# Field tiles of four fields over 32 partitions, each used with a state and with its exchanged halves

## The diff under test

A field tile now holds four fields, each over 32 partitions, so a block has 8 tiles (2 MB) instead of 16 (4 MB). Every tile is used twice in a layer: by one item with h as it stands (two copies of its 64 rows), and by an item four places later with a second arrangement of h, in which the two 32-row halves are exchanged in each copy; the weights are laid out to match on the host. `h0` and `h1` no longer have a bank of PSUM each: one bank holds the straight arrangement, one the turned one, and both layers use them in turn. ScalarE writes the turned arrangement in four evictions of 32 partitions for each layer. The fields placed for the first two items of block 0, their selection matrices and their eight matmuls go; four instead of two filling matmuls stand in that place. The evictions of the kept halves y0 and y1 move to other places of ScalarE's list, and TensorE's first part of the top layer is spread over three places of the last block.

```diff
 PAIRS = KT // 2
+QUAD = 32
+QUADS = P // QUAD
+TILES = FIELDS // QUADS
+MATES = TILES // 2
+LOADS = 2
 SHIFTS = FIELDS // 2
...
 ACT_H0 = (12, 13)
-ACT_Y0 = 15
+ACT_Y0 = 5
+ACT_TURN = (-1, -1, 0, 1)
+ACT_Y1 = 10
 DVE_SQ = 5
 DVE_Z0 = (6, 7)
 DVE_SUM2 = 7
@@ -97,8 +104,8 @@
 PE_LAYER0 = 7
 GATHER_AT = (4, 5, 5, 6, 7, 7, 8, 8)
 WARM = 8
-WARM_GAP = 2
-PE_TOP1 = 7
+WARM_GAP = 4
+PE_TOP1 = {7: (0, 1), 13: (2,)}
 
 SEL_AT, SEL_WIDE = 8, FIELDS + SHIFTS
...
         x4 = sb("x4", [P, TOK])
-        xrep = sb("xrep", [P, 2, KT, TOK])
+        xrep = sb("xrep", [P, 2, TILES, TOK])
         z0 = sb("z0", [P, KT0 - 1, TOK])
...
         acc0, acc1, acc2 = psum[:, 0, :], psum[:, 1, :], psum[:, 2, :]
-        h0, h1 = psum[:, 3, :], psum[:, 4, :]
+        h_same, h_turned = psum[:, 3, :], psum[:, 4, :]
...
         spread_hi, spread_lo = z_hi[:, 1, 0, :], z_hi[:, 1, 1, :]
-        select_rep = z_hi[:, 3, 0, :].rearrange("p (k m) -> p k m", m=P)
-        rep_placed = [psum[:, 1:3, :], psum[:, 6:8, :]]
-        h0_rows = y2[:, :]
         emb_hi, emb_lo = z_hi[:, 2, 0, 0:WIDE], z_hi[:, 2, 0, WIDE:2 * WIDE]
 
 
-        top1_acc = [psum[:, bank, 0:CORE_ROWS] for bank in (0, 3, 5, 1)]
+        top1_acc = [psum[:, bank, 0:CORE_ROWS] for bank in (0, 5, 1, 3)]
         top2_acc = [psum[:, bank, 0:CORE_ROWS] for bank in (4, 6)]
         top3_acc = psum[0:1, 7, 0:CORE_ROWS]
 
...
         x4_ready, zsq_ready, z0_ready = sem("x4_ready"), sem("zsq_ready"), sem("z0_ready")
-        rep_loaded = [[sem(f"rep_loaded_{turn}_{g}") for g in range(KT // 4)] for turn in range(2)]
...
         l0_done = sem("l0_done")
-        h0_ready, h1_ready = sem("h0_ready"), sem("h1_ready")
+        h0_ready, h0_turned = sem("h0_ready"), sem("h0_turned")
+        h1_ready, h1_turned = sem("h1_ready"), sem("h1_turned")
...
             def load_rep(n, g):
 
-                runs = {} if n else {"max_dma_last_dim": 2048}
+                tiles = TILES // LOADS
                 if n >= 2:
-                    sp.wait_ge(z_ready, items_until(n - 2, ITEMS.index((2, 2 * g + 1))))
-                for half in range(2):
-                    first = half * KT + 4 * g
-                    fields = x_rows[n, first:first + 4, :].rearrange("(o k) t -> o (k t)", o=1)
-                    sp.dma_start(xrep[half * HALF:(half + 1) * HALF, n % 2, 4 * g:4 * g + 4, :]
+                    sp.wait_ge(z_ready, items_until(n - 2, ITEMS.index((2, MATES + (g + 1) * tiles // 2 - 1))))
+                for q in range(QUADS):
+                    first = q * TILES + g * tiles
+                    fields = x_rows[n, first:first + tiles, :].rearrange("(o k) t -> o (k t)", o=1)
+                    sp.dma_start(xrep[q * QUAD:(q + 1) * QUAD, n % 2, g * tiles:(g + 1) * tiles, :]
                                  .rearrange("p k t -> p (k t)"),
-                                 fields.broadcast_to([HALF, 4 * TOK]), **runs).then_inc(rep_loaded[n % 2][g], 16)
+                                 fields.broadcast_to([QUAD, tiles * TOK])).then_inc(rep_loaded[n % 2][g], 16)
 
             sp.dma_start(ids_sb[:, :, :], index).then_inc(ids_loaded, 16)
             store_x(0)
             sp.wait_ge(x_stored[0], 16)
-            load_rep(0, 1)
-            load_rep(0, 2)
+            for g in range(LOADS):
+                load_rep(0, g)
...
             load_z0(1)
-            load_rep(0, 0)
 
             sp.wait_ge(w_lo_ready, 2)
...
                 load_z0(n)
-                for g in range(KT // 4):
+                for g in range(LOADS):
                     load_rep(n, g)
             load_top()
...
-            def place_group():
-
-                pe.wait_ge(z0_ready, KT0 - 1)
-                for p, pair in enumerate(rep_placed):
-                    for m in range(2):
-                        s = select_rep[:, 2 * p + m, :]
-                        pe.matmul(pair[:, m, :], s, spread_hi, start=True, stop=False)
-                        mm = pe.matmul(pair[:, m, :], s, spread_lo, start=False, stop=True)
-                    mm.then_inc(group_placed, 1)
-
...
             def layer0(n):
                 if n:
 
+                    pe.wait_ge(y0_ready, n)
                     pe.wait_ge(z0_ready, KT0 - 2 + 2 * n)
...
-            def top1_kept():
-
-                pe.wait_ge(top_loaded, 16 * 8)
-
-                pe.wait_ge(y01_summed, BLOCKS - 1)
-                pe.wait_ge(y0_ready, BLOCKS)
-                pe.wait_ge(z_ready, items_until(STEPS - 1, L1_END))
-                for m, acc in enumerate(top1_acc):
-                    cols = bass.ts(m, P)
-                    if acc is top1_acc[-1]:
-                        pe.wait_ge(y1_ready, BLOCKS)
-                    pe.matmul(acc, wt1_sb[0:DENSE, 2, cols], dense_sb[:, :], start=True, stop=False)
-                    pe.matmul(acc[:, 0:EARLY], wt1_sb[:, 0, cols], cin01[:, 0:EARLY], start=False, stop=False)
+            def top1_kept(m):
+
+                if m == 0:
+                    pe.wait_ge(top_loaded, 16 * 8)
+                    pe.wait_ge(y01_summed, BLOCKS - 1)
+                    pe.wait_ge(y0_ready, BLOCKS)
+                if m == 2:
+                    pe.wait_ge(y1_ready, BLOCKS)
+                if m == 3:
+                    pe.wait_ge(z_ready, items_until(STEPS - 1, ITEMS.index((2, MATES - 1))))
+                cols = bass.ts(m, P)
+                pe.matmul(top1_acc[m], wt1_sb[0:DENSE, 2, cols], dense_sb[:, :], start=True, stop=False)
+                pe.matmul(top1_acc[m][:, 0:EARLY], wt1_sb[:, 0, cols], cin01[:, 0:EARLY], start=False, stop=False)
 
...
                 pe.matmul(acc0, w0_sb[:, 0, :], w0_sb[:, 0:4, :].rearrange("p k c -> p (k c)"), start=True, stop=True)
             place_fields()
             layer0(0)
-            place_group()
             for _ in range(WARM_GAP):
 
-                pe.matmul(h1, w0_sb[:, 0, :], w0_sb[:, 0:4, :].rearrange("p k c -> p (k c)"), start=True, stop=True)
+                pe.matmul(acc2, w0_sb[:, 0, :], w0_sb[:, 0:4, :].rearrange("p k c -> p (k c)"), start=True, stop=True)
             pe.wait_ge(w_whole_loaded, 16)
             pe.wait_ge(w_hi_ready, 2)
...
-                        act.wait_ge(z_ready, items_until(n - 1, L1_END))
-                    relu(h0[HALF:P, :], acc0[HALF:P, :], bias_sb[HALF:P, 1:2])
+                        act.wait_ge(z_ready, items_until(n - 1, ITEMS.index((2, MATES - 1))))
+                    relu(h_same[HALF:P, :], acc0[HALF:P, :], bias_sb[HALF:P, 1:2])
                 else:
-                    relu(h0[0:HALF, :], acc0[HALF:P, :], bias_sb[HALF:P, 1:2]).then_inc(h0_ready, 1)
+                    relu(h_same[0:HALF, :], acc0[HALF:P, :], bias_sb[HALF:P, 1:2]).then_inc(h0_ready, 1)
+
+            def turn_h0(n, q):
+
+                if n and q == 0:
+                    act.wait_ge(z_ready, items_until(n - 1, L2_END))
+                rows = slice(HALF, HALF + QUAD) if q % 2 else slice(HALF + QUAD, P)
+                relu(h_turned[q * QUAD:(q + 1) * QUAD, :], acc0[rows, :], bias_sb[rows, 1:2]).then_inc(h0_turned, 1)
 
...
             def begin_layer0():
 
-                act.wait_ge(l0_done, 1)
-                relu(h0_rows[HALF:P, :], acc0[HALF:P, :], bias_sb[HALF:P, 1:2])
-                relu(h0_rows[0:HALF, :], acc0[HALF:P, :], bias_sb[HALF:P, 1:2]).then_inc(h0_rows_ready, 1)
-                act.wait_ge(h0_rows_ready, 1)
-                act.activation(h0, h0_rows, ACT.Copy).then_inc(h0_ready, 1)
-                end_y0(0)
+                end_h0(0, 0)
+                end_h0(0, 1)
 
             def end_layer1(n):
 
                 layer_done(act, n, 1)
-                if n:
-                    act.wait_ge(z_ready, items_until(n - 1, L2_END))
-                relu(h1[0:HALF, :], acc1[0:HALF, :], bias_sb[0:HALF, 3:4])
-                relu(h1[HALF:P, :], acc1[0:HALF, :], bias_sb[0:HALF, 3:4]).then_inc(h1_ready, 1)
+                act.wait_ge(z_ready, items_until(n, L1_END))
+                relu(h_same[0:HALF, :], acc1[0:HALF, :], bias_sb[0:HALF, 3:4])
+                relu(h_same[HALF:P, :], acc1[0:HALF, :], bias_sb[0:HALF, 3:4]).then_inc(h1_ready, 1)
+                for q in range(QUADS):
+                    rows = slice(0, QUAD) if q % 2 else slice(QUAD, HALF)
+                    relu(h_turned[q * QUAD:(q + 1) * QUAD, :], acc1[rows, :], bias_sb[rows, 3:4]).then_inc(h1_turned, 1)
+
+            def end_y1(n):
+
                 relu(y01[HALF:P, n % 2, :], acc1[HALF:P, :], bias_sb[HALF:P, 2:3]).then_inc(y1_ready, 1)
 
...
                                   ap=[first.ap[0], [1, FIELDS], [SHIFTS // PER, PER]])
                 copied = act.activation(select[:, 1 + j, :].rearrange("p (f i) -> p f i", i=PER), shifted, ACT.Copy)
-            for k in range(4):
-                first = bias_sb[:, SEL_AT + k:SEL_AT + k + 1]
-                halves = bass.AP(tensor=first.tensor, offset=first.offset, ap=[first.ap[0], [KT, 2], [0, HALF]])
```

(56 more changed lines are left out.)

## The computation

```python
# e: (2048, 32, 16), gathered from 32 tables by ids
x0 = h = e
for i in range(3):                       # CROSS_SIZES = [128, 128, 128]
    G = h.shape[1]                       # 32, then 64, then 64
    z = (x0[:, :, None, :] * h[:, None, :, :]).reshape(B, 32 * G, 16)
    y = relu(einsum('oc,bce->boe', W[i], z) + b[i])
    if i != 2:
        x_keep, h = y[:, :64], y[:, 64:] # half is kept, half goes on
    else:
        x_keep = y
    xs.append(x_keep)
c = sum(concatenate(xs, axis=1), axis=2)             # (2048, 256)
m = relu(concatenate([c, dense_ctx], 1) @ W_top1 + b_top1)
m = relu(m @ W_top2 + b_top2)
out = m @ W_top3
```

## Baseline

| | |
|---|---|
| time, median of 3 runs | 292.68 us (290.92 to 308.74) |
| profiled execution | 291.0 us; span of its slowest core 289.1 us |
| spans of the 8 cores | 279.2 to 289.1 us |
| TensorE busy | 260.9 us (90%) |
| VectorE busy | 223.2 us (77%) |
| GpSimd busy | 215.5 us (75%) |
| ScalarE busy | 160.2 us (55%) |
| DMA | 48.09 MB, mean 166 GB/s |
| field tiles | 64 transfers of 512 KB, median 18.2 us from issue to landing |
| mean granted TensorE clock of the slowest core | 0.965 |

### Its profile

The page is one execution under the profiler, slowest core; times in us unless marked ns, Lnnn a source line. Parts: engine busy times, 40 slices in busy tenths (PEclk is TensorE's granted clock), DMA queues, the critical chain, the costliest instruction groups (busy, mean ns, idle before and its releaser), DMA issues.

```text
span 289.1 us, 2730 instructions; the slowest of 8 cores (279.2 to 289.1 us)
## 1 busy us (share of the span) xinstructions
PE 260.9 (90%) x866; PEld 162.5 (56%) x866; DVE 223.2 (77%) x210; ACT 160.2 (55%) x198; POOL 215.5 (75%) x133
## 2 busy tenths in 40 slices
PE   0999916999759999999999999999999999999997
PEld 0445603457445676567656755675567556755764
DVE  0357617599296999899989998999899989949520
ACT  4246421487226883688278827872787377627213
POOL 4776983099972998899889988998899349924800
PEclk9999985999979999999999999999999999996899
DMA  6849299996699859967995899489957999100000
GB/s 153 240 83 203 60 212 244 227 222 152 143 231 220 193 167 244 231 143 210 230 223 124 229 228 231 102 226 220 214 122 210 220 220 242 29 0 0 1 0 2
DMA packets 17697, 48.09 MB, mean 166 GB/s; under 512 B 3377, under 2 KB 9090, under 8 KB 14098
## 3 DMA queue, kind: packets, MB, share of 16 engines
q1 hardware_dynamic: 12850, 44.66, 66.9%
q10 hardware_dynamic: 2784, 2.72, 3.5%
q0 software_dynamic: 2048, 0.53, 2.0%
HBM read 47.14 MB, written 0.75 MB: 166 GB/s over the span
## 4 chain that ended last, share of the span: by engine, by line
POOL 42%; PE 27%; issue 23%; DVE 4%; ACT 2%; DMA 2%; ACTq 0%; POOLq 0%; DVEq 0%
POOL z_lo_P L364 28%; POOL emb L353 14%; PE psum L438 5%; PE psum L455 4%; PE psum L444 4%; PE psum L504 4%; PE psum L445 3%; DMA xrep<-w0b 2%; DVE z_cut L733 2%; PE psum L420 1%; PE psum L490 1%; PE psum L470 1%; PE psum L471 1%; ACT y L531 1%; DVE psum L733 1%
## 5 line engine op out<-in xcount | busy, mean ns | idle before, releaser
L364 POOL TENSOR_TENSOR z_lo_P<-z_cut,z_hi 128x1024 fp32r<-128x1024 f32 x64 | 151.8, 2400 | 37.5 <-ACT z_hi L602 37.3
L444 PE MATMUL psum<-z_hi,w_hi 128*128 128x512 f32 x192 | 82.4, 429 | 15.0 <-ACT z_hi L602 10.0
L602 ACT ACTIVATE z_hi<-z_cut 128x1024 fp32r<-128x1024 f32 x64 | 67.8, 1059 | 32.1 <-DVE z_cut L733 22.1
L445 PE MATMUL psum<-z_hi,w_lo 128*128 128x512 f32 x192 | 77.0, 401 | 0.0
L353 POOL DMA_INDIRECT emb<-table,index_sb x64 | 63.2, 988 | 17.7 <-issue 17.1
L733 DVE TENSOR_TENSOR z_cut<-xrep,psum 128x1024 f32<-128x1024 f32 x62 | 74.0, 1214 | 0.9 <-DMA xrep<-x_rows 0.9
L438 PE MATMUL psum<-z_whole,w_full 128*128 128x512 f32 x128 | 63.2, 618 | 0.4 <-issue 0.4
L444 PEld LDWEIGHTS psum<-z_hi,w_hi 128*128 128x128 f32 x192 | 36.9, 192 | 34.6 <-ACT z_hi L602 18.8
L733 DVE TENSOR_TENSOR z_whole<-xrep,psum 128x1024 f32<-128x1024 f32 x32 | 38.9, 1215 | 16.6 <-ACT psum L531 13.5
L455 PE MATMUL psum<-z_lo_P,w_hi 128*128 128x512 f32 x128 | 48.3, 459 | 2.6 <-POOL z_lo_P L364 2.5
L733 DVE TENSOR_TENSOR psum<-xrep,psum 128x1024 f32<-128x1024 f32 x32 | 39.2, 1224 | 4.4 <-DMA xrep<-x_rows 4.0
(11 more groups left out here) (62 smaller groups left out, 124.6 us busy)
## 6 DMA issues: line engine op xcount, KB each, us to landing
xrep<-x_rows SPq DMA_DIRECT2D x64, 512.0 KB, 18.2
z<-x_rows SPq DMA_DIRECT2D x14, 512.0 KB
x<-x_rows SPq DMA_DIRECT2D x7, 256.0 KB, 3.6
xrep<-w_cut ACTq DMA_DIRECT2D x2, 768.0 KB
emb<-table,index_sb POOLq DMA_INDIRECT x64
w_full<-w_whole ACTq DMA_DIRECT2D x1, 512.0 KB
x_rows<-emb SPq DMA_DIRECT2D x8, 64.0 KB, 1.5
wt_sb<-wt SPq DMA_DIRECT2D x2, 256.0 KB, 20.0
```

Of the source, the lines that this page charges most:

```text
L364: pool.tensor_tensor(z_lo["P"][:, slot(b, it, "P", LOW_RING["P"]), :, :], z_cut[:, slot(b, it, "P", CUT_RING), :, :], z_hi[:, slot(b, it, ...
L444: pe.matmul(acc, w_hi[:, w, m, :], z_hi[:, z, m, :], start=(first and m == 0), stop=False)
L445: mm = pe.matmul(acc, w_lo[:, w, m, :], z_hi[:, z, m, :], start=False, stop=(last and m == 1))
L602: act.activation(z_hi[:, slot(b, it, "DP", HIGH_RING), :, :], z, ACT.Copy).then_inc(hi_ready, 1)
```

## A guess before measuring

Data arrival was taken to hold the first two blocks, while steady blocks had little to give on TensorE, VectorE and GpSimd. Sum: 292.7 - 8 - 6.6 + 1.5 = 279.6, likeliest 279 us, 8 in 10 between 273 and 287.

## On the chip

Faster: a run takes 3.3% less time than it did.

The changed kernel takes 282.24 us (median of 5 runs, 280.96 to 284.09) against 292.68 us before (median of 5, 290.92 to 308.74). The ratio is 0.9674, with a 95% interval of 0.9611 to 0.9738: 3.3% faster. The forecast was 279 us, between 273 and 287.

The account below looks back on a forecast made before the run.

Parts of the forecast that it names:

- Block 1: Stretch from layer 0 of block 1 to layer 0 of block 2: falls from 35.2 to about 28.6 us, 6.6 us saved.
- Block 0: Start of kernel: products at 42.97 and 54.03 us move to near 39 and near 46, 8 us saved.
- the price of dropping the placed fields: Block 0 near 28 us, where placed fields served before: about 2 to 3 us lost.
- the slow clock: Block 0, after TensorE's stall: the product at 54.03 us, freed of it and its own wait, starts near 46.
- The turned evictions: Eight added ScalarE evictions, 5.2 us a block, mostly hidden: 0.2 us a block on the path, 1.5 us in all.
- The reason given for hiding: Start of each block: TensorE stands behind VectorE, so most of the added 5.2 us of evictions hides.
- The strongest way to the other side: Turned halves precede each layer's first roundings; half of 5.2 us showing in eight blocks costs 21 us, near 299 us.

## Looking back

### Why the time fell, and where the forecast stood

**What the gain is.** Twice the field volume stood in the one sync queue ahead of small transfers that the first two blocks wait for. The main cause of the 3.3% is that this volume halved there. With the second copy of the field tiles put back into the transfers of blocks 0 and 1 alone, and all else as changed, the kernel took 293.25 us, 1.0004 times the kernel before. With the second copy in blocks 2 to 7 alone it stayed at 0.9698 times (the change itself: 0.9674), with steady blocks of 29.20 us against 29.22. The forecast placed the gain there, in the first two blocks, and that held. Two limits: on the middle cores the second copy gave back 7.6 of the 9.3 us won by layer 0 of block 2, so up to 1.7 us may come from the new order of the start; and no run tells waiting in the queue from sharing the DMA engines.

**Block 1: 6.6 us forecast, 6.0 measured.** The reason given was that the load that feeds the squares stood in the queue behind block 1's 4 MB, ending in VectorE's wait of 5.34 us. It held, in one more step than was said: the load itself took 5.8 us before and 5.9 us after; what stood in the queue were two stores, 96 KB together, that it waits for, and they held it for 16.2 us before and 1.3 us after. The 0.6 us that lacks is the longer steady block, below. The size holds for the slowest core alone: three of the eight cores had no long block there before (29.1 to 29.7 us), and the middle cores gained 3.7 us in it and 5.6 in block 0.

**Block 0: 8 us forecast, 4.2 measured on the slowest cores.** This is the term that was mis-sized. The direction held, and so did the price of dropping the placed fields (the third item's product moved from 27.88 to 30.69 us, forecast 2 to 3 us later). The product of item 6, the last but one of layer 1, at 42.97 us before, was forecast near 39 and came at 40.22; the first product of layer 2, at 54.03 us before, was forecast near 46 and came at 49.47. The 3.5 us between those last two have three parts.

- 1.2 us: the product of item 6 came that much later than forecast, behind the squares (VectorE took the squares at 39.56 us on this core; before, at 38.25). On the middle cores it came about as before (37.4 and 37.8 us), as was assumed.
- 1.7 us: the slow clock, which the forecast had gone altogether. TensorE idled 2.86 us on this core and then ran at a mean granted clock of 0.58. From item 6's first pass to layer 0 it took 5.37 us; two other cores of the same run, at 1.00 and without a gap, took 3.69 us for the same matmuls. The difference is an estimate from these rows.
- 0.6 us: the rest.

TensorE on the slowest core, and the granted clock there (the number behind the busy times), then TensorE on core 2:

```profile
37.34 1.88 PE L431 MATMUL psum<-z_whole,w_full 128*128 128x512 f32 x4
38.66 1.03 PE L448 MATMUL psum<-z_lo_P,w_hi 128*128 128x512 f32 x2
42.55 0.50 PE L437 MATMUL psum<-z_hi,w_hi 128*128 128x512 f32 x1 [2.86 <-ACT z_hi L603]
...
44.13 3.48 PE L431 MATMUL psum<-z_whole,w_full 128*128 128x512 f32 x4
46.76 1.32 PE L448 MATMUL psum<-z_lo_D,w_hi 128*128 128x512 f32 x2
...
44.00:48.00 4.00, 4.00 (x8) 1.82 (x8) 1.96 (x2) 0.00 (x0) 3.19 (x4) 0.58 1.03 215
...
39.19 0.49 PE L437 MATMUL psum<-z_hi,w_hi 128*128 128x512 f32 x1 [0.94 <-ACT z_hi L603]
...
42.88 2.74 PE L413 MATMUL psum<-z,w_sb 128*128 128x512 f32 x6
```

The Trainium skill, "TensorE: Matmul & The Clock Gate", Part 1, says of the clock gate that its setting is binary, 1.2 or 2.4 GHz, with no level between. The trace agrees in that the 0.58 is a mean of both: from the start of an item's four whole-weight matmuls to the start of the next group it took 2.63 us (44.13 to 46.76), twice the 1.32 us of such an item at full clock (37.34 to 38.66). The other seven cores had a clock of 1.00 from 40 to 48 us and started layer 0 of block 1 at 42.9 to 46.3 us. Three filling matmuls in that gap kept every core's clock at 1.00 and gained nothing (0.9795 times the kernel before; layer 0 of block 1 at 44.9 to 49.3 us), and on the slowest core of that run, where TensorE had no gap to fill, they pushed the next item back.

**The turned evictions: 1.5 us forecast, 3.0 us in five blocks measured.** The mechanism was right: eight evictions of 0.65 us, 5.2 us a block, nearly all hidden in ScalarE's idle time. The size was off: 0.2 us a block was forecast and 0.60 came (28.62 to 29.22 us). With all eight left out, the block was 28.5 to 28.8 us and the kernel took 279.07 us; with only the four of layer 0's h left out it was 28.5 to 28.8 us and 279.06 us. So what shows is the four that stand at the start of layer 1, 2.6 us of work put in a place that had 2.1 us for it: ScalarE had idled 0.52 and 1.20 us before two roundings there, 0.32 us of which is idle still, and the eviction of y0, 0.68 us, had moved behind the squares (0.52 + 1.20 - 0.32 + 0.68 = 2.08). With those four left out ScalarE idled 1.23 and 1.21 us before the same two roundings, which comes to the same. The four behind layer 1 cost nothing; that this is because TensorE has layer 0 to do there is argued, not shown. The reason given for hiding, TensorE's distance behind VectorE, covers the roundings nearly (TensorE was held up by some 0.25 us before the third item's) but not the squares, which VectorE waits for itself (0.95 us, before 0.27).

Moving the squares ahead of a rounding took VectorE's wait away and made the block longer still, 29.84 us: TensorE then stood 0.69 us for that rounding.

**The tail: not forecast, -1.5 us on the slowest cores, but +1.5 us at full clock.** The granted clock in the last block of the slowest core, before (262 to 270 us) and after:

```profile
262.00:266.00 4.00, 4.00 (x9) 2.28 (x9) 4.00 (x4) 2.94 (x3) 1.96 (x1) 0.59 0.00 0
266.00:270.00 4.00, 4.00 (x9) 2.20 (x8) 3.97 (x5) 1.31 (x3) 4.00 (x3) 0.55 0.00 0
...
255.00:259.00 4.00, 3.94 (x7) 1.93 (x8) 4.00 (x4) 3.91 (x6) 1.61 (x1) 0.57 0.00 0
```

Before, the way from layer 0 of block 7 to the end took 55.4 to 55.5 us on the three cores whose clock stayed at 1.00, 57.0 to 57.1 us on the three with one slow stretch of some 4 us, and 58.6 to 58.7 us on the two with 8 us; the slowest core was one of these. After, it took 56.9 to 57.2 us on all eight, four of them with a slow stretch and four without. So at full clock the tail is about 1.5 us longer than before, and the slowest core gained only because 8 us of slow clock had made its tail 3.2 us longer before. With the four turned evictions of layer 0's h left out the tail was 56.5 to 56.8 us; what the rest of that 1.5 us is, and what decides the clock there, no run tried.

**The strongest way to the other side** was that half of the 5.2 us of each block would show, for 299 us. It did not: 0.6 of 5.2 us shows. The reason given for it, that the turned halves stand ahead of the first roundings, names the right place.

**The sum.** In spans, -4.2 - 6.0 + 3.0 - 1.5 = -8.7 us, against -8 - 6.6 + 1.5 = -13.1 forecast. The medians moved by 10.4 us. The kernel ended 3 us above the likeliest time, within the range. Some of that nearness is luck: 1.5 of the 8.7 us came from the clock in the tail of the slowest core, which the forecast did not have.

### What to carry to other kernels

When a volume is cut, ask which small transfer stands behind it in the same queue and who waits for that one; here the gain was there alone, and only as long as the queue was behind, and a second copy into an unused tile, put back one stage at a time, shows it at once. When work is added to an engine with idle time, compare it with the gaps of the stretch in which it is put, not with the idle time of the whole block. A wait that appears on another engine can then be a sign of the full list: here, moving one entry forward only passed the delay on. And before a wait of the slowest core is priced, read the same stretch on the others: here three of eight did not have it, and the clock of a few microseconds was worth as much as a term of the sum.

### What the runs showed of the hardware

- Two stores of 64 and 32 KB took 15.3 and 16.7 us to land behind what was left of block 1's 4 MB of loads in the same queue (13.6 and 14.8 us with the old volume put back); in the changed kernel, whose 2 MB were through or nearly so, they took 1.6 and 1.8 us.
- The same program with the same loads starts layer 0 of block 2 at times 9 us apart on the eight cores (80.1 to 89.2 us) while the queues are full, and 5 us apart (72.1 to 77.1 us) with half the volume; with the old volume put back in the first two blocks it was 11.5 us apart again (77.5 to 89.0). The metric is the slowest core, so part of the gain is that the cores lie closer together: spans of 279.2 to 289.1 us before, 275.1 to 280.4 us after.
- In the steady blocks the DMA share went from 0.86 to 0.54 and, with the tiles loaded twice, to 0.69, with no change in the mean duration of VectorE's products (1.21 to 1.22 us) or in the block.
- ScalarE's evictions from PSUM to PSUM took 646 ns over 32 partitions (mean of 64) and 652 ns over 64 (mean of 32), both 512 wide.
- In the last block of the kernel before, TensorE's granted clock was 0.55 to 0.59 for 8 us with TensorE busy all the time, and each 4 us of that made the tail 1.6 us longer.
